# First graph layer: gather each edge row once and relay its slots by semaphores

### What is the reference?

```python
def _L0_gnn_ref(x, Wv, bv, wq, bq, wk, bk, src, dst):
    h = x @ Wv + bv
    q = h @ wq + bq
    k = h @ wk + bk
    e = q[src] + k[dst]
    c = jnp.where(e > 0, e, 0.2 * e)
    m = jax.ops.segment_max(c, dst, num_segments=n)
    ex = jnp.exp(c - m[dst])
    s = jax.ops.segment_sum(ex, dst, num_segments=n)
    attn = ex / s[dst]
    return jax.ops.segment_sum(h[src] * attn[:, None], dst, num_segments=n)

x = x + _L0_gnn_ref(_layernorm(x), ..., src, dst)     # edges sorted by dst
x = x + _L0_ffn_ref(_layernorm(x)[None], ...)[0]
x = x + _L1_gnn_ref(_layernorm(x), src, dst, ...)
x = x + _L1_ffn_ref(_layernorm(x)[None], ...)[0]
```

### What was edited?

Each edge row is now gathered once: 831 rows, in blocks of four, into a ring of 24 slots (six blocks). Tables made ahead of the loop hold the slot of each item, the row that a turn needs last and the item after which a row is done. SyncE relays: it counts landed rows up in one semaphore and frees a block when the sums of its last row are done. ScalarE reads the ready count and four slots into registers each turn, copies the query columns out of the ring two turns ahead, after its rescaling, and issues the loads of the edges' rows that SyncE issued. TensorE reads the slots into registers before the sums, and takes the totals from the bf16 one-hots times three bf16 parts of `w` and of `w` times the score, which VectorE splits in six operations and adds up after. The sums wait for `W` item by item. The source table, read again only in the second layer, is stored to DRAM after its making and loaded there again; the first layer's indices come from an input laid out in columns.

```diff
-IRUN = 4
+RELAY = 4
+RBLOCKS = -(-EROWS // RELAY)
+RING0 = 6
+SLOTS0 = RING0 * RELAY
+RPAD = -(-EROWS // SLOTS0) * SLOTS0
...
+def load_slots(nc, s, engine, b):
+    return nc.values_load_multi_w_load_instructions(s.slot_i[0:1, ds(b * GROUP, GROUP)], engines=(engine,), min_val=0,
+                                                    max_val=SLOTS0 - 1)[1]
...
+                sp.dma_start(s.src_td[:, :], src_t[:, :, :].rearrange("p i c -> p (i c)")).then_inc(m_keep, 16)
+                sp.wait_ge(m_keep, 16)
...
+                v.tensor_scalar(s.done_i[0:1, 0:EROWS], done_f[:, :], 1.0, None, ALU.add)
+                v.tensor_scalar(s.ready_i[0:1, :], row_f[0:1, GROUP - 1:ITEMS:GROUP], 1.0, None, ALU.add)
+                v.wait_ge(m_t, 2)
+                for k in range(2):
+                    v.scalar_tensor_tensor(s.slot_i[0:1, k * 512:(k + 1) * 512], pt[k][0:1, :], -float(SLOTS0),
+                                           row_f[0:1, k * 512:(k + 1) * 512], ALU.mult, ALU.add)
...
-        R = sb("e_R", [P, RING, GROUP, CH, HCOLS])
-        idx = sb("e_idx", [P, 2, IRUN, COLS], I32)
+        R = sb("e_R", [P, SLOTS0, CH, D + 1])
+        idx = sb("e_idx", [P, 2, SLOTS0, CH], I32)
+        qcol = sb("e_qcol", [P, 2, GROUP, CH])
...
+        w = sb("e_w", [P, 2, 2, COLS])
+        rest = sb("e_rest", [P, 2, 2, COLS])
+        parts = sb("e_parts", [P, COLS, 2, KPARTS], BF16)
...
-        pL = ctx.enter_context(nc.psum_tensor("e_pL", [P, GROUP, 2], F32))
+        pL = ctx.enter_context(nc.psum_tensor("e_pL", [P, GROUP, 2, KPARTS], F32))
...
                 def gather(i, u):
-                    b = 2 * IRUN * i + u
-                    h, r = u // IRUN, u % RING
-                    if not first(i) or u >= RING:
-                        g.wait_ge(m_sum, 2 * (b - RING + 1))
+                    cycle, k = u // RING0, u % RING0
+                    if not (first(i) and u < RING0):
+                        g.wait_ge(m_free, 2 * RING0 * i + u - RING0 + 1)
                         g.sem_inc(s.passed, 1)
-                    if u % IRUN == 0:
-                        g.wait_ge(m_idx, 2 * i + h + 1)
+                    if k == 0:
+                        g.wait_ge(m_idx[cycle], 16 * (i + 1))
                         g.sem_inc(s.passed, 1)
-                    if u % IRUN == IRUN - 1:
-                        fetch_indices(b + 1, 1 - h)
-                    for n in range(COLS):
-                        g.indirect_dma_start(R[:, r, n // CH, n % CH, 0:D + 1], None, s.hq_d[:, :],
-                                             bass.IndirectOffsetOnAxis(ap=idx[:, h, u % IRUN, n:n + 1], axis=0)
-                                             ).then_inc(m_g[r], 16)
-                g.wait_ge(m_one, 1)
-                fetch_indices(0, 0)
-                turns(g, GROUPS, 2 * IRUN, gather)
+                    for r in range(k * RELAY, (k + 1) * RELAY):
+                        for j in range(CH):
+                            g.indirect_dma_start(R[:, r, j, :], None, s.hq_d[:, :],
+                                                 bass.IndirectOffsetOnAxis(ap=idx[:, cycle, r, j:j + 1], axis=0)
+                                                 ).then_inc(m_g[k], 16)
+                turns(g, RBLOCKS, 2 * RING0, gather)
...
+                def indices(i, cycle):
+                    sp.dma_start(idx[:, cycle, :, :], src_cols[:, ds((2 * i + cycle) * SLOTS0, SLOTS0), :]
+                                 ).then_inc(m_idx[cycle], 16)
+                def landed(i, u):
+                    sp.wait_ge(m_g[u % RING0], 16 * CH * RELAY * (2 * i + u // RING0 + 1))
+                    sp.sem_inc(m_ready, RELAY)
+                def relay(i, u):
+                    if u >= 2:
+                        landed(i, u - 2)
+                    elif not first(i):
+                        landed(i - 1, u - 2 + 2 * RING0)
+                    if u == 2 and not isinstance(i, int):
+                        indices(i, 1)
+                    elif u == 2 + RING0:
+                        indices(i + 1, 0)
+                    if not first(i) or u >= RING0:
+                        freed = (2 * RING0 * i + u - RING0) * RELAY + RELAY - 1
+                        done = sp.value_load(s.done_i[0:1, ds(freed, 1)], min_val=1, max_val=ITEMS)
+                        sp.wait_ge(m_sum, done)
+                        sp.sem_inc(m_free, 1)
...
-                    pe.wait_ge(m_g[u], 16 * COLS * (i + 1))
+                    pe.wait_ge(m_qcol, b + 1)
                     for j in range(CH):
-                        last = pe.transpose(pQ[:, j * P:(j + 1) * P], R[:, u, :, j, QCOL], s.ident[:, :])
+                        last = pe.transpose(pQ[:, j * P:(j + 1) * P], qcol[:, u % 2, :, j], s.ident[:, :])
                     last.then_inc(m_q, 1)
...
                 def totals(i, u):
                     b = RING * i + u
+                    pe.wait_ge(m_parts, b + 1)
+                    if before(i, u, RING):
+                        pe.wait_ge(m_dab, b)
                     for n in range(COLS):
-                        pe.wait_ge(m_W, COLS * b + n + 1)
-                        if n == 0 and before(i, u, RING):
-                            pe.wait_ge(m_dab, b)
-                        last = pe.matmul(pL[:, n // CH, :], W[:, u % 2, n, :], R[:, u, n // CH, n % CH, ONECOL:HCOLS],
-                                         start=n % CH == 0, stop=n % CH == CH - 1)
+                        last = pe.matmul(pL[:, n // CH, :, :], OH[:, u % 2, n, :], parts[:, n, :, :], start=n % CH == 0,
+                                         stop=n % CH == CH - 1)
                     last.then_inc(m_l, 1)
-                def sums(i, u, half):
+                def sums(i, u, half, slots):
                     b = RING * i + u
                     if not first(i) or u >= 2:
                         pe.wait_ge(m_tmp, (b - 2) * GROUP + 2 * half + 2)
                     for n in (2 * half, 2 * half + 1):
+                        pe.wait_ge(m_W, COLS * b + (n + 1) * CH)
                         for j in range(CH):
                             last = pe.matmul(pA[:, u % 2, half, n % 2, :], W[:, u % 2, n * CH + j, :],
-                                             R[:, u, n, j, 0:D], start=j == 0, stop=j == CH - 1)
-                    last.then_inc(m_sum, 1)
+                                             R[:, ds(slots[n], 1), j, 0:D], start=j == 0, stop=j == CH - 1)
+                        last.then_inc(m_sum, 1)
                 def step(i, u, left=None):
                     if left != 0:
                     totals(i, u)
                     if left != 0:
                         turn_maxima(*after(i, u, RING))
-                    sums(i, u, 0)
-                    sums(i, u, 1)
+                    slots = load_slots(nc, s, ENGINE.PE, RING * i + u)
+                    sums(i, u, 0, slots)
+                    sums(i, u, 1, slots)
...
+                def load(i, u):
+                    b = RING * i + u
+                    if not first(i) or u >= 2:
+                        act.wait_ge(m_mx, b - 1)
+                    act.dma_start(drow[:, u % 2, :, :], s.drow_d[ds(b * GROUP, GROUP), :].partition_broadcast(P)
+                                  ).then_inc(m_row[u % 2], 16)
+                    act.dma_start(seg[:, u % 2, :], s.seg_d[ds(b * GROUP, GROUP), :]).then_inc(m_row[u % 2], 16)
+                def copy_queries(i, u):
+                    b = RING * i + u
+                    rows = act.value_load(s.ready_i[0:1, ds(b, 1)], min_val=1, max_val=EROWS)
+                    slots = load_slots(nc, s, ENGINE.Activation, b)
+                    act.wait_ge(m_ready, rows)
+                    for n in range(GROUP):
+                        last = act.copy(qcol[:, u % 2, n:n + 1, :], R[:, ds(slots[n], 1), :, QCOL])
+                    last.then_inc(m_qcol, 1)
                 def step(i, u, left=None):
                     factors(i, u)
                     if left != 0:
                         weights(*after(i, u, RING))
                     rescale(i, u)
+                    if left is None or left > 2:
+                        load(*after(i, u, RING, 3))
+                    if left is None or left > 1:
+                        copy_queries(*after(i, u, RING, 2))
...
-                    v.tensor_scalar(rl[:, :], pL[:, :, 0], 1e-30, None, ALU.max).then_inc(m_v, 1)
-                    v.tensor_scalar(none[:, :], pL[:, :, 0], 0.5, -BIG, ALU.is_lt, ALU.mult)
+                    v.tensor_reduce(tot[:, u % 2, :, :], pL[:, :, :, :], X, ALU.add).then_inc(m_v, 1)
                     fill(0)
...
+                def split(i, u, part):
+                    b = RING * i + u
+                    base = LINKS_P * b
+                    if part == 0:
+                        v.wait_ge(m_w, b + 1)
+                        v.tensor_tensor(w[:, u % 2, 1, :], w[:, u % 2, 0, :], c[:, 1, :, :].rearrange("p n c -> p (n c)"),
+                                        ALU.mult).then_inc(m_split, 1)
```

(105 more changed lines are left out.)

34 lines of the change are left out of this document (14 added, 20 removed).

### What did one profiled run look like?

One profiled execution on the slowest core, in us unless ns is written; L12 is line 12 of the kernel. 1 busy time (PEld: TensorE's weight loads), 2 busy tenths in 40 slices (PEclk: granted clock), 3 DMA queues, 4 the chain that ended last, 5 costly groups with the idle time before them and its releaser, 6 DMA issues. The chain is left out here.

```text
span 6927.0 us, 135492 instructions
## 1 busy us (share of the span) xinstructions
PE 5485.6 (79%) x27521; PEld 4492.3 (65%) x27523; DVE 4874.5 (70%) x15126; ACT 3630.4 (52%) x10138; POOL 4101.4 (59%) x4853
## 2 busy tenths in 40 slices
PE   7577777777877776899989777777777777776499
PEld 4466666666666661799965566666666666654498
DVE  5677777777777777333356788989888988878622
ACT  4344444444444444433321788888888888864133
POOL 4677777777777775000011777777777777754122
PEclk9688888888788885899999899999999999987699
DMA  5444444444444446211135888888888888865211
GB/s 144 115 129 129 129 129 129 128 129 129 129 129 129 129 129 226 62 55 55 55 123 186 281 286 288 286 289 286 288 288 288 287 287 286 289 210 189 73 55 46
DMA packets 628643, 1211.88 MB, mean 175 GB/s; under 512 B 107668, under 2 KB 334856, under 8 KB 628582
## 3 DMA queue, kind: packets, MB, share of 16 engines
q0 software_dynamic: 244608, 752.35, 35.5%
q1 hardware_dynamic: 313460, 368.96, 17.6%
q10 hardware_dynamic: 70514, 89.90, 3.8%
HBM read 1074.36 MB, written 136.43 MB: 175 GB/s over the span
## 5 line engine op out<-in xcount | busy, mean ns | idle before, releaser
L652 POOL DMA_INDIRECT e_R<-hq_d,e_idx x1856 | 1803.4, 972 | 557.7 <-issue 547.0
L1652 POOL DMA_INDIRECT h_R<-qv_d,h_idx x1856 | 1757.0, 947 | 555.1 <-issue 521.9
L1703 PE MATMUL h_pA<-h_R,h_OH 128*128 128x256 f32 x3712 | 1030.7, 440 | 490.5 <-ACT h_OH L1752 414.5
L1703 PEld LDWEIGHTS h_pA<-h_R,h_OH 128*128 128x128 f32 x3712 | 804.3, 222 | 715.6 <-ACT h_OH L1752 390.7
L719 PE MATMUL e_pA<-e_R,e_W 128*128 128x256 f32 x3712 | 1237.9, 505 | 0.0
L719 PEld LDWEIGHTS e_pA<-e_R,e_W 128*128 128x128 f32 x3712 | 954.3, 264 | 194.5
L1688 PE MATMUL h_pK<-h_kt,h_OHT 128*128 128x256 f32 x3712 | 846.2, 380 | 20.6 <-DMA h_kt<-k_d 14.7
L1688 PEld LDWEIGHTS h_pK<-h_kt,h_OHT 128*128 128x128 f32 x3712 | 704.0, 190 | 125.3 <-DMA h_kt<-k_d 15.5
L757 ACT ACTIVATE e_ab<-e_dab 128x8 f32<-128x8 f32 x232 | 48.4, 209 | 1380.1 <-DVE e_dab L869 1380.1
L1752 ACT ACTIVATE h_OH<-h_OH,h_ssum,h_minus 128x128 f32<-128x128 f32 x1856 | 739.4, 480 | 7.8
L1780 DVE TENSOR_TENSOR h_prod<-h_pK,h_R 128x1024 f32<-128x1024 f32 x464 | 561.7, 1221 | 240.6 <-DMA h_R<-qv_d,h_idx 224.5
(11 more groups left out here) (317 smaller groups left out, 8974.7 us busy)
## 6 DMA issues: line engine op xcount, KB each, us to landing
h_kt<-k_d SPq DMA_DIRECT2D x928, 128.0 KB
e_drow<-drow_d SPq DMA_DIRECT2D x232, 256.0 KB
h_drow<-drow_d SPq DMA_DIRECT2D x232, 256.0 KB, 5.7
e_R<-hq_d,e_idx POOLq DMA_INDIRECT x1856
h_R<-qv_d,h_idx POOLq DMA_INDIRECT x1856, 5.1
x_d<-f_x SPq DMA_DIRECT2D x98, 256.0 KB, 3.0
gxrow<-x_d SPq DMA_DIRECT2D x98, 256.0 KB, 2.6
qv_d<-p_qvk ACTq DMA_DIRECT2D x98, 256.0 KB, 2.1
```

The source lines that it names most:

```text
L652: g.indirect_dma_start(R[:, r, n // CH, n % CH, 0:D + 1], None, s.hq_d[:, :], bass.IndirectOffsetOnAxis(ap=idx[:, h, u % IRUN, n:n + 1], a ...
L1652: g.indirect_dma_start(R[:, r, n // CH, n % CH, :], None, s.qv_d[:, :], bass.IndirectOffsetOnAxis(ap=idx[:, k, r, n:n + 1], axis=0)).then_ ...
L1703: last = pe.matmul(pA[:, n // 2, n % 2, :], OH[:, u % 2, n * CH + j, :], R[:, u % DEEP, n, j, D:], start=j == 0, stop=j == CH - 1)
```

### What were the times without the change?

| | us |
| --- | --- |
| Median of 3 runs (6928.63 to 6932.3) | 6932.17 |
| The profiled execution's own time | 6928.78 |
| Span of the profiled execution | 6927.0 |
| PE / DVE / ACT / POOL busy | 5485.6 / 4874.5 / 3630.4 / 4101.4 |

### What was expected?

A loop through ScalarE, not the gathers, was to bound the first layer's edge loop at about 13.3 us a turn. 232 x (13.3 - 10.2) is 720 us, plus 10 for preparation: 7,660 us, range 7,380 to 7,880.

### Faster or slower?

The edit cost 11.5% of the run time.

| | us | ratio to before, 95% interval |
| --- | --- | --- |
| Before, median of 4 runs (6928.63 to 6932.3) | 6931.36 | |
| After, median of 4 runs (7725.32 to 7733.28) | 7728.02 | 1.1153 [1.1135, 1.117] |
| Span of the profiled execution after | 7731.5 | |

The change costs 797 us. Nearly all of it lies in the first layer's edge loop: from the first to the last of its sums the trace of before has 2364.5 us (260.4 to 2624.9; the "about 300 to 2700" above was rough) and that of after 3156.0 (268.8 to 3424.8), 791.5 us more. With the 231 turns between, and about 5 us for the last turn's own sums, a turn went from 10.2 to 13.6 us. The preparation ends 8 us later (260.4 to 268.8), and what follows the loop is 5 us longer.

A forecast was written before the change was run, and what follows sets the result against it.

The forecast's parts named there:

- The main cause: First layer's edge loop: a loop closed through ScalarE, about 13.3 us a turn, not 9.1, so gathers no longer bind.
- The loop's terms: ScalarE's loop per turn: 10.4 us already there, some 3.3 added, 0.1 for totals, 0.5 hidden; about 13.3 us.
- From the scan to the factors' exponential: Edge loop, first part of the loop through ScalarE: 5.70 us from the scan's start, read from the profile before.
- 0.5 hidden: ScalarE's turn: part of the register loads may hide behind the rescaling, say 0.5 us off the loop.
- The two DMA issues: ScalarE's turn: two issues of 0.34 us each enter the loop, within some 3.3 us added.
- The five register loads: ScalarE's turn: one load for the ready count and four for the slots add about 1.8 us to the loop.
- The copies: ScalarE's turn: four small copies of query columns, at about 0.2 us each, enter the loop.
- VectorE's longer totals: Edge loop: the extra link of VectorE's totals adds 0.1 us to the loop through ScalarE.
- the four slot loads ahead of the sums delay a shorter loop: TensorE's turn in the edge loop: its slot loads delay only a loop shorter than ScalarE's; no size given.
- The other side: Edge loop: ScalarE's loads and issues overlap its rescaling wholly, the gather floor holds, 6,690 us; chance of faster 0.06.
- The six splitting operations and the bf16 totals: Edge loop: VectorE's splitting and TensorE's cheaper totals run beside the loop through ScalarE; no time added.
- the source table: Preparation: parking the source table adds an estimated 10 us.

### Why was the prediction right, and where its steps were off?

**The way and the size were right.** 7,660 us were forecast with a range of 7,380 to 7,880, and 7,728 measured. The main cause is the one named: ScalarE reads a ready count and four slots into registers and copies the query columns behind its rescaling, and TensorE's next transposes wait for that, so that one turn's scan, factors, weights, rescaling, register loads, copies and transposes follow each other in a closed loop of 13.6 us where the gathers had allowed 10.2. With the copies moved to the head of ScalarE's turn, and nothing else, the kernel took 7,103.5 us: 625 of the 797 us. With TensorE's four slot loads moved to the head of its turn as well it took 6,929.1 us, 1.0002 [0.9993, 1.0012] of before: the rest.

**The loop's terms.** From the scan to the factors' exponential 5.70 us were forecast and 5.71 measured; from there to the end of the rescaling 4.3 and 4.33; from the transposes' release to the scan 0.4 and 0.48. For what the change puts between rescaling and transposes the forecast was 3.3 us less 0.5 hidden, 2.8; it was 3.12, 2.59 without work and 0.53 of copies. The two DMA issues, put at 0.7 us, took 0.34 and 0.51, but only the last 0.33 lay behind the end of the rescaling. The five register loads, put at 1.8 us, cost 2.0: read ahead of time they left 0.56 of 2.59 us. The copies, put at 0.8 us, overlap and took 0.53. The 0.1 us put for VectorE's longer totals did not show. So the terms missed in both directions and partly made up for each other: that the loop came out within 0.3 us, 13.3 for 13.6, is in part luck. With the DMA issues behind the copies ScalarE stood 1.2 us less, but the sums ran 1.0 us longer at a lower clock, and the kernel still took 7,728.4 us.

**The step that fell: "the four slot loads ahead of the sums delay a shorter loop".** It was shorter, but only just. With the slot loads moved alone the kernel took 7,715.1 us, 13 less, as that step would have it. But each time that ScalarE's part was shortened, this way was the next: the early register loads won 341 us where 508 were expected, mostly because the rescaling then waited for the sums, 133 us in all. TensorE's loop was never priced, nor that its sums would run longer at a lower granted clock: 6.58, 6.59 and 6.30 us in the turns shown with the copies, the slot loads and the DMA issues moved, against 5.31 in the change as measured.

**The other side was priced wrongly.** If ScalarE's work hid, 6,690 us was said, by the gathers alone. With it hidden and the slot loads too, the kernel took 6,929.1 us. What held it there for the most part is a cost that the forecast had not seen. VectorE's pass of four turns, longer by the split and the sums of the parts, stood 3.9 us in the mean once in each pass (210.5 us in 54 stands), while 5 packets were moved on the instruction queue per pass. With that loop written out for two turns the stands and the packets went and the kernel took 6,760.8 us. The 71 us left to the forecast's 6,690 are about as long as GpSimd still waited for freed blocks, 80.8 us; no run takes that apart. So in the end the change is worth something, 2.5% of the time, but only with three waits taken out that it had brought in.

**What was right but beside the path.** The six splitting operations and the bf16 totals as such did run beside the loop in the measured change; the totals' matmuls took 0.34 us in the turn read for 1.90 before. The preparation, with the source table's way through DRAM and the tables made ahead, ends 8 us later; 10 were forecast for the source table, an estimate that named no row. The 1,061 us that GpSimd waited for SyncE were an effect and not a cause: the relay was left as it was in every run, and the wait shrank with the turn, to 80.8 us in the fastest kernel.

### What carries over to other kernels?

When a ring is made smarter, look where its bookkeeping is read: register loads can cost more than several small operations (here 2.0 us on ScalarE for two reads of five values, where the four copies took 0.53), and where they stand between the end of one turn and the start of the next they are paid in every turn, while the same reads at the head of the turn, in a wait that is there anyway, hide in that wait (0.56 of 2.59 us were left here). Before moving work off a bottleneck, follow each new wait backward until it comes round to itself; the longest such loop is the turn. And when a loop gets longer in instructions, look for instruction packets in its stretch (5 in a pass here, with stands of 3.9 us in the mean).

### What did the runs show of the hardware?

**With VectorE's longer pass came packets on the instruction queue.** From 350 to 2,300 us the profile counts 6,671 operations of VectorE before the change, in 191 turns, and 5,716 after it, in 143 turns: about 140 and 160 in a pass over four turns (register reads and branches are not counted). With the longer pass and both register reads early, the instruction queue moved 5 packets in a pass (124 in 1,000 us) and VectorE stood once in each pass, 3.9 us in the mean and up to 4.6. In the same 1,000 us the queue moved none in the kernel before, and none with the longer pass cut to two turns. The packets are spread over the pass: between the scans at 1530.76 and 1571.30 us they fall in the microseconds that begin at 1531, 1537, 1550, 1564 and 1569, and only the last of these lies in the 3.7 us stand ahead of the second scan. In the change as measured the queue moved its 5 packets a pass too (90 in 1,000 us), but no such stand shows: ahead of every scan VectorE waits for the transposes, 4.4 us in the mean. The run with two turns in a pass shows that packets and stands go together with the longer pass (168 us); that VectorE stood for its own code is inferred from this, and no view ties the packets to its engine. No run tries a pass between the two lengths.

**TensorE's sums took back what ScalarE had won.** With the DMA issues moved, 1.2 us less idle time on ScalarE and 1.0 us more for the sums gave the same 7,728 us; the mean granted clock in the loop was 0.63 for 0.75. In the turn of the measured change it fell from 1.00 to 0.50 just after a stand of TensorE of 3.9 us, and was back at 1.00 about 3.3 us into the sums (0.62 in the microsecond from 1515); in the turn looked at with the DMA issues moved it fell within a stand of 2.7 us (0.74 in the microsecond from 1507) and was back about 5.2 us into the sums (0.64 in the microsecond from 1517). What makes it fall and rise, no run here shows.

**ScalarE's register reads began before its last operations had ended.** In the run with the DMA issues moved, the copies start 1.39 us after the end of the rescaling at 1519.64, but 2.23 us after its last operations were started at 1518.80. The same loads cost 2.0 us by the run that read them early (2.59 less 0.56), more than 1.39, so they must have begun while the last operations still ran.
